# Attention and a switch feed-forward layer: routing from raw rows with arg max and counts reordered, and the end's full tiles activated from the bank

### What does this kernel compute?

```python
# x: 4096 tokens (2 batches x 2048) of 128 values, float32
x = x + attention(layernorm(x))        # 16 heads of 8; every score goes through a tanh
t = layernorm(x)                       # 4096 x 128
logits = t @ switch_w + switch_b       # 8 experts
route_prob = softmax(logits)
routes, p_max = argmax(route_prob), max(route_prob)
for e in range(8):                     # w1: 128 x 512, w2: 512 x 128
    h = gelu(t @ w1[e] + b1[e])        # tanh form
    y = h @ w2[e] + b2[e]
    out = where(routes == e, y, out)
x = x + out * p_max
```

### Which lines change?

The logits are computed from the transposed raw rows, and the norm is applied to them: times the reciprocal deviation, plus an offset made from the mean, the column sums of `switch_w` (a new small job `sums`) and the bias. The arg max is taken from the logits; the exponentials come from one tanh in place of two sigmoids. TensorE adds the counts of the tokens before into the same bank, with a second matmul that accumulates. At the end `add_bias` stands ahead of the last block, ScalarE writes the last chunk's normalised rows, tiles 16 and 17 are turned in the loop, the weights of tiles 18 and 19 are copied by ScalarE and not GpSimd, and the GELU of tiles 16 to 20 reads the bank with `b1` as its bias.

```diff
-    STAGED_EARLY = IN_LOOP + WORK_BUFS
+    STAGED_EARLY = IN_LOOP + 2
...
-            for x in range(IN_LOOP + 2, STAGED_EARLY):
-                stage_early(x)
 
             pool.wait_ge(pads_stored, 16 * (E + 1))
+            pool.wait_ge(last_rows, 1)
             store_rows(NCH - 1)
...
-                act.activation(sp_[:], lg[:], ACT.Sigmoid)
-                act.activation(sn_[:], lg[:], ACT.Sigmoid, scale=-1.0).then_inc(esig_ready, 1)
+                act.activation(th[:], lg[:], ACT.Tanh, scale=0.5).then_inc(esig_ready, 1)
...
+            def gelu_from_bank(x):
+
+                act.wait_ge(up_done, x - IN_LOOP + 1)
+                if x < IN_LOOP + 2:
+                    act.wait_ge(misc_free, misc_no["turn", x] + 1)
+                else:
+                    act.wait_ge(down_done, x - IN_LOOP - 1)
+                for f in range(FC):
+                    last = act.activation(fg[:, x % 2, f * P:(f + 1) * P], psum[:, 2 + x % 2, f * P:(f + 1) * P],
+                                          ACT.Gelu_apprx_tanh, bias=fb1[:, x % WORK_BUFS, f:f + 1])
+                last.then_inc(gelu_ready, 1)
...
+            act.activation(warm[:], iota_p[:], ACT.Gelu_apprx_tanh)
+            gelu_from_bank(IN_LOOP)
+            stage_late(IN_LOOP + 2)
+            gelu_from_bank(IN_LOOP + 1)
+            stage_late(IN_LOOP + 3)
+            act.wait_ge(mean_ready, NCH)
+            for t in range(TPC):
+                last = act.activation(rows[:, t, 0:D], rows[:, t, D:2 * D], ACT.Identity,
+                                      scale=rs[:, 0, OUT_ROWS + t:OUT_ROWS + t + 1], bias=mean_rs[:, t:t + 1])
+            last.then_inc(last_rows, 1)
             route_sigmoids(NCH - 1)
-
-            act.activation(warm[:], iota_p[:], ACT.Gelu_apprx_tanh)
...
-            for x in range(IN_LOOP, NT):
-                gelu_tile(x)
+            for x in range(IN_LOOP + 2, FULL):
+                gelu_from_bank(x)
                 if x + 2 == FULL:
                     act.wait_ge(sched_ready, 3)
-                if STAGED_EARLY <= x + 2 < NT:
+                stage_late(x + 2)
...
-                def logits():
+                def turned_rows():
                     full("lnt", c)
                     dve.tensor_copy(tt[:], misc).then_inc(misc_free, 1)
+
+                def offsets():
...
+                    dve.scalar_tensor_tensor(mean_rs[:], mv[:, at, 0], -1.0, rs[:, 0, at], ALU.mult,
+                                             ALU.mult).then_inc(mean_ready, 1)
+                    dve.wait_ge(mean_ready, c + 1)
+                    link(dve.tensor_tensor(lg_off[:], mean_rs[:].unsqueeze(2).to_broadcast([P, TPC, E]),
+                                           sw_sum[:].unsqueeze(1).to_broadcast([P, TPC, E]), ALU.mult))
+                    link(dve.tensor_tensor(lg_off[:], lg_off[:], swb[:].unsqueeze(1).to_broadcast([P, TPC, E]), ALU.add))
...
+                def logits():
                     full("logits", c)
                     dve.tensor_tensor(lg[:], misc[:, 0:TPC * E].rearrange("p (t e) -> p t e", e=E),
-                                      swb[:].unsqueeze(1).to_broadcast([P, TPC, E]), ALU.add).then_inc(misc_free, 1)
+                                      rs[:, 0, OUT_ROWS:OUT_ROWS + TPC].unsqueeze(2).to_broadcast([P, TPC, E]),
+                                      ALU.mult).then_inc(misc_free, 1)
                     dve.wait_ge(misc_free, misc_no["logits", c] + 1)
+                    link(dve.tensor_tensor(lg[:], lg[:], lg_off[:], ALU.add))
                     link(dve.tensor_reduce(lmax[:], lg[:], AX.X, ALU.max))
+                    link(dve.tensor_tensor(cand[:], lg[:], lmax[:].unsqueeze(2).to_broadcast([P, TPC, E]), ALU.is_ge))
...
-                    for t in range(TPC):
-
-                        dve.tensor_tensor(rank[:, 0, t, :], rank[:, 0, t, :], run[:], ALU.add)
-                        link(dve.tensor_tensor(run[:], run[:], rank[:, 1, t, :], ALU.add))
...
-            residual()
-            take_turned(IN_LOOP)
-            take_turned(IN_LOOP + 1)
-            logits()
-            add_b1(IN_LOOP)
-            routes()
-            add_b1(IN_LOOP + 1)
-            ranks()
-            take_turned(IN_LOOP + 2)
-            finish_tile(IN_LOOP)
-            schedule(run[:], FULL, NT)
...
+            residual()
+            turned_rows()
+            take_turned(IN_LOOP + 2)
+            offsets()
+            logits()
+            shares()
+            ranks()
+            take_turned(IN_LOOP + 3)
+            finish_tile(IN_LOOP)
+            finish_tile(IN_LOOP + 1)
+            take_turned(IN_LOOP + 4)
+            schedule(run[:], FULL, NT)
...
-                    pe.matmul(misc[:, 0:TPC * E], upper[:], oh, start=True, stop=True)
-                    pe.matmul(misc[:, TPC * E:2 * TPC * E], ones[:], oh, start=True, stop=True).then_inc(misc_full, 1)
+                    pe.matmul(misc[:, 0:(TPC + 1) * E], ones[:], before[:].rearrange("p t e -> p (t e)"),
+                              start=True, stop=False)
+                    pe.matmul(misc[:, 0:TPC * E], upper[:], onehot[:].rearrange("p t e -> p (t e)"),
+                              start=False, stop=True).then_inc(misc_full, 1)
...
+            up(IN_LOOP)
+            job("wo", NCH - 1)
             up(IN_LOOP + 1)
+            turn_rows(IN_LOOP + 2)
+            job("lnt", NCH - 1)
+            turn_rows(IN_LOOP + 3)
+            down(IN_LOOP)
+            job("logits", NCH - 1)
+            up(IN_LOOP + 2)
+            down(IN_LOOP + 1)
             job("rank", NCH - 1)
-            turn_rows(IN_LOOP + 2)
-            down(IN_LOOP)
...
+            up(IN_LOOP + 3)
+            turn_rows(IN_LOOP + 4)
+            for x in range(IN_LOOP + 2, FULL):
                 down(x)
-            up(FULL - 1)
-            down(FULL - 2)
-            down(FULL - 1)
+                if x + 2 < FULL:
+                    up(x + 2)
+                if IN_LOOP + 5 <= x + 3 < FULL:
+                    turn_rows(x + 3)
             turn_rows(FULL)
             turn_rows(FULL + 1)
             up(FULL)
```

More of the change, by code:

```diff
@@ L219, in build @@
         lmax = sb("lmax", [P, TPC])
-        sp_ = sb("sig_pos", [P, TPC, E])
-        sn_ = sb("sig_neg", [P, TPC, E])
+        lg_off = sb("lg_off", [P, TPC, E])
+        mean_rs = sb("mean_rs", [P, TPC])
+        th = sb("tanh", [P, TPC, E])
         ex = sb("ex", [P, TPC, E])
-        emax = sb("emax", [P, TPC])
         esum = sb("esum", [P, TPC])
@@ L227, in build @@
         onehot = sb("onehot", [P, TPC, E])
-        rank = sb("rank", [P, 2, TPC, E])
+        before = sb("before", [P, TPC + 1, E])
+        rank = sb("rank", [P, TPC, E])
         run = sb("run", [P, E])
@@ L347, in build @@
         act_turns = sem("act_turns")
+        mean_ready = sem("mean_ready")
+        last_rows = sem("last_rows")
         staged = sem("staged")
@@ L476, in _ @@
             assert made[0] == CONSTS
+            pool.memset(before[:, 0, :], 0.0).then_inc(tables_made, 1)
+            pool.iota(iota_below[:], pattern=[[1, E]], base=-E, channel_multiplier=0,
+                      allow_small_or_imprecise_dtypes=True).then_inc(tables_made, 1)
             pool.memset(pad_rows[:, 0:TOKEN], 0.0).then_inc(pads_made, 1)
@@ L638, in stage_late, with gelu_tile @@
                 act.activation(stage[:, r, :], experts[:, bass.ds(e * EW, EW)], ACT.Copy).then_inc(staged_late, 1)
-            route_sigmoids(NCH - 1)
-            act.activation(warm[:], iota_p[:], ACT.Gelu_apprx_tanh)
[L644 to L648, removed]
-            for x in range(IN_LOOP, NT):
-                gelu_tile(x)
+            def gelu_from_bank(x):
[8 more added lines that the diff above has]
+                last.then_inc(gelu_ready, 1)
+            def gelu_tile(x):
+                act.wait_ge(hidden_ready, x - FULL + 1)
+                act.wait_ge(down_done, x - IN_LOOP - 1)
+                act.activation(fg[:, x % 2, :], fh[:, x % 2, :], ACT.Gelu_apprx_tanh).then_inc(gelu_ready, 1)
+            act.activation(warm[:], iota_p[:], ACT.Gelu_apprx_tanh)
[8 more added lines that the diff above has]
+            last.then_inc(last_rows, 1)
+            route_sigmoids(NCH - 1)
+            for x in range(IN_LOOP + 2, FULL):
+                gelu_from_bank(x)
                 if x + 2 == FULL:
                     act.wait_ge(sched_ready, 3)
-                if STAGED_EARLY <= x + 2 < NT:
+                stage_late(x + 2)
+            for x in range(FULL, NT):
+                gelu_tile(x)
+                if x + 2 < NT:
                     stage_late(x + 2)
@@ L715, in normalise @@
                 for t in range(TPC):
-                    last = dve.tensor_scalar(dst[:, t, :], src[:, t, :], mv[:, t, 0:1], rs[:, 0, t:t + 1],
+                    last = dve.tensor_scalar(dst[:, t, :], src[:, t, :], mv[:, OUT_ROWS + t, 0:1],
+                                             rs[:, 0, OUT_ROWS + t:OUT_ROWS + t + 1],
```

(140 more changed lines are left out.)

65 lines of the change are left out of this document (27 added, 38 removed).

### Where does the old version spend its time?

One profiled execution on the slowest core, in us unless ns is written; L12 is line 12 of the kernel. 1 busy time (PEld: TensorE's weight loads), 2 busy tenths in 40 slices (PEclk: granted clock), 3 DMA queues, 4 the chain that ended last, 5 costly groups with the idle time before them and its releaser, 6 DMA issues.

```text
span 1063.1 us, 19023 instructions
## 1 busy us (share of the span) xinstructions
PE 937.3 (88%) x7513; PEld 307.4 (29%) x7513; DVE 412.6 (39%) x1292; ACT 977.1 (92%) x794; POOL 104.6 (10%) x147
## 2 busy tenths in 40 slices
PE   3898999998899989998899888899899989997695
PEld 3222322222122212221222212233232222232685
DVE  7465353632244205430533133123322235224664
ACT  1899999899999999999999999999999999996274
POOL 2000000001010000100010001111030101222243
PEclk8899999899999999999999999999999999999598
DMA  5200000000000000000200000100000001800121
GB/s 132 61 1 2 1 2 1 1 1 21 2 11 11 1 1 1 21 1 1 85 21 2 1 1 11 51 11 21 2 30 4 6 1 45 212 19 6 43 81 28
DMA packets 30935, 25.28 MB, mean 24 GB/s; under 512 B 8169, under 2 KB 28270, under 8 KB 30848
## 3 DMA queue, kind: packets, MB, share of 16 engines
q1 hardware_dynamic: 27632, 17.62, 6.3%
q0 software_dynamic: 2784, 6.33, 1.8%
q10 hardware_dynamic: 432, 0.13, 0.0%
HBM read 12.33 MB, written 12.20 MB: 23 GB/s over the span
## 4 chain that ended last, share of the span: by engine, by line
ACT 38%; issue 27%; PE 27%; DVE 6%; POOL 0%; ACTq 0%; DVEq 0%; POOLq 0%
ACT ring L605 36%; PE psum L1559 13%; PE psum L1541 5%; PE psum L1610 2%; PE psum L1619 2%; PE psum L1377 1%; DVE ft L926 1%; ACT work L617 1%; PE psum L1515 0%; PE psum L1389 0%; PE psum L1415 0%; PE psum L1477 0%; DVE work L736 0%; PE psum L1505 0%; DVE nt_b L674 0%
## 5 line engine op out<-in xcount | busy, mean ns | idle before, releaser
L605 ACT ACTIVATE ring<-psum 128x1536 f32<-128x1536 f32 (+1 forms) x683 | 927.6, 1646 | 13.4 <-PE psum L1541 13.2
L1559 PE MATMUL psum<-ring,vw 128*32 128x512 f32 x4096 | 548.9, 608 | 21.3 <-DVE ft L926 16.7
L1541 PE MATMUL psum<-qm,kw 32*128 32x512 f16 x2048 | 268.7, 388 | 58.8 <-ACT ring L605 57.6
L1541 PEld LDWEIGHTS psum<-qm,kw 32*128 32x128 f16 x2048 | 66.7, 91 | 516.9 <-ACT ring L605 491.4
L1559 PEld LDWEIGHTS psum<-ring,vw 128*32 128x32 f32 x4096 | 82.0, 108 | 140.4 <-issue 130.4
L926 DVE SCALAR_TENSOR_TENSOR ft<-psum,own_rows,ft 128x512 f32<-128x512 f32 x40 | 30.0, 751 | 165.6 <-PE psum L1559 165.5
L505 POOL DMA_INDIRECT out_dram<-fo,fr x39 | 38.0, 975 | 286.4 <-DVE fo L1069 286.1
L512 POOL COPY rows<-tok_i 128x4 int32<-128x4 int32 x8 | 2.0, 251 | 641.8 <-DVE slot_i L993 641.8
L1610 PE MATMUL psum<-work 128*128 128x128 f32 x184 | 29.6, 313 | 5.4 <-DVE work L1320 5.1
L648 ACT ACTIVATE work<-work 128x512 f32<-128x512 f32 x23 | 14.5, 629 | 20.9 <-DVE work L1312 20.8
L1076 DVE TENSOR_TENSOR work<-psum,work 128x512 f32<-128x512 f32 x16 | 11.1, 691 | 57.8 <-PE psum L1515 57.8
(11 more groups left out here) (185 smaller groups left out, 661.9 us busy)
## 6 DMA issues: line engine op xcount, KB each, us to landing
slot_rows<-pad_rows SPq DMA_DIRECT2D x8, 645.0 KB, 9.4
fr<-slot_rows SPq DMA_DIRECT2D x39, 129.0 KB, 2.1
xres<-in_L_attn_x_dram SPq DMA_DIRECT2D x8, 256.0 KB, 4.5
experts<-in_L_ffn_w_dram SPq DMA_DIRECT2D x8, 256.0 KB, 3.1
kw<-in_L_ffn_w_dram SPq DMA_DIRECT2D x8, 256.0 KB, 4.3
out_dram<-fo,fr POOLq DMA_INDIRECT x39, 2.2
experts<-in_L_ffn_b_dram SPq DMA_DIRECT2D x32, 0.5 KB, 2.5
experts<-in_L_ffn_b_dram SPq DMA_DIRECT2D x8, 64.0 KB, 3.1
```

The source lines that it names most:

```text
L605: act.activation(ring[:, r0:r0 + n, :], psum[:, b0:b0 + n, :], ACT.Sigmoid, scale=SHARP / SPLIT ** 2, bias=-SHARP * THRESHOLD).then_inc(si ...
L1541: last = pe.matmul(psum[:, u % BUFS * UNIT + t % UNIT, :], kw[rows_j, at:at + P], qm[rows_j, s % Q_SLOTS, g, :], start=True, stop=True, ti ...
L1559: last = pe.matmul(acc[QR * j:QR * (j + 1), :], vw[:, at:at + QR], ring[:, slot_of[q * HG + j], :], start=(q in block_of), stop=(q + 1 in ...
```

### How long did it take before?

| what | value |
|---|---|
| time, median of 3 | 1065.52 us |
| profiled execution, its own time | 1065.0 us |
| its span | 1063.1 us |
| ScalarE busy | 977.1 us, 92% |
| TensorE busy | 937.3 us, 88% |
| VectorE busy | 412.6 us, 39% |
| 800 to 975 us: ScalarE, TensorE, VectorE busy | 174.0, 161.6, 51.5 us; clock 1.00 |
| 975 to 997 us: the same | 3.1, 10.3, 16.3 us; clock 0.65 |
| 997 to 1015 us: the same | 5.7, 13.4, 11.6 us; clock 0.67 |
| 1015 to 1063 us: the same | 31.2, 36.7, 26.5 us; clock 0.94 |
| the schedule of tiles 21 to 38 on VectorE | 997.7 to 1003.1 us |
| an up projection (8 matmuls) from 1004.30 us, from 1017.17 us | 2.08 us, 1.13 us |

### What did the forecast say?

ScalarE was taken to bound the kernel until the last score sigmoid near 974 us, then a serial chain over the engines to 1012 us. Terms 7.5 + 1 - 2.5 = 6 us; predicted 1059.3 us, range 1056 to 1062.5.

### Faster or slower?

New time over old: 0.9925, so faster.

The changed kernel takes 1057.06 us (median of 4 runs, 1056.16 to 1057.89) against 1065.53 us (median of 4): the ratio is 0.9925, with a 95% interval of 0.991 to 0.994.

What follows compares the result with a forecast made beforehand.

Steps and rivals of the forecast that it cites:

- The sum: Whole kernel: 7.5 us from turning the first remaining row tile earlier, plus 1 in the loop, minus 2.5 for slow matmuls: 6.
- The chain to the slots: After the last score sigmoid: shorter serial work over residual, statistics and routing puts the slots near 991.5 us instead of 996.9.
- The schedule: Behind the slots at the end: about 5.5 us long, ending near 1000 us; first row fetch moves there from 1005.2.
- The first row tile: At the end: turned when the last full tile's down projection ends, near 1004.5 us instead of 1012.0, 7.5 us earlier.
- ScalarE's 8.7 us gap: Between tiles 17 and 18 at the end: it closes, since tile 18's activation stands ahead of the schedule.
- The low clock in front of the tail: TensorE idles before the remaining row tiles; first up projections take 2.1 us, not 1.1, giving back 2 to 3 us.
- The loop: Until about 974 us: one small ScalarE table function fewer in each of seven chunks, together worth about 1 us.
- the term put at nothing: Other routing work in the loop: no gain or loss counted, as it lies on VectorE, idle more than half the time.
- The strongest rival: Seven chunks: tanh outside the sigmoid's table costs two loads each, 18 us, ending near 1077; slower by over 0.2%: chance 0.05.

### Why was the prediction right, and where it missed?

**The outcome.** Forecast were 1059.3 us with a range of 1056 to 1062.5; measured were 1057.06 us, against 1065.53 before: faster by 0.75%. The main cause is the stretch between the last score sigmoid and the first tile made of the last chunk's rows: it fell from 37.96 to 28.35 us. Some 5.6 us of that are a shorter routing chain (the schedule ends 23.5 us behind the last sigmoid and not 29.1), and 4.0 us are full tiles that no longer queue behind the schedule (the turn follows it by 4.9 us and not 8.9). With the new routing and the old end the profiled span ended 5.5 us earlier, counted from the last sigmoid; with the new end and the old routing 2.5 us earlier; with both 8.7 us.

**The sum: its total is in part luck.** The forecast added 7.5 us for an earlier first row tile and 1 us for the loop, and took off 2.5 us for a low clock behind it: 6 us (from 1065.5 that is 1059.5, not the 1059.3 it states). In the profiled executions the three terms were 9.6, -1.5 and -0.9 us, together 7.2 (the medians of the times differ by 8.5). They missed by +2.1, -2.5 and +1.6 us, so the errors partly cancel.

**The chain to the slots: right, and undersized.** The forecast had them near 991.5 us; they stood at 990.8, though the sigmoids ended 1.5 us late. Counted from the last sigmoid the gain is 7.6 us (22.8 to 15.2) where 5.4 was forecast. By pieces of the two traces: last sigmoid to the residual's end 6.1 to 4.8 us, from there to the logits less their maximum 9.8 to 6.7, from there to the one-hot 4.0 to 0.6, and from there to the slots 2.9 to 3.2. The two large ones are the second, with the transposes beside the statistics and the normalisations off the path, and the third. In the third the arg max no longer waits for ScalarE's sigmoids and the reciprocal, and the forecast did not name the other half: before, VectorE stood 1.27 us for tile 16's up projection and then added its bias (0.69 us), so that the reciprocal began at 991.84, 1.5 us behind the sigmoids' end. With the old routing and the new end that piece was 2.7 us, with the new routing and the old end 0.6. In the first piece the gate product took 1.64 us beside GpSimd's weight copies and 0.69 without them. The output projection took 1.61 us, most of it at the lower clock (granted 0.64), and now 1.13 at the full clock; why the clock is still full there is not shown, as it is with the old end put back too. Moving the bias addition (1.76 us, then 0.69) can have given little by itself: before, it ended at 979.38 us and the output projection at 979.41. On the slow VectorE operations the Trainium skill agrees, "GPSIMD Engine Reference", section 1: GpSimd shares its SBUF interfaces with VectorE, and VectorE instructions with two SBUF inputs contend for them.

**The schedule: near, with a wait not named.** Forecast near 1000, measured 999.1 us. The forecast's own terms do not give its number: slots at 991.5, the 0.8 us of before and 5.4 us of schedule end at 997.8. The 7.6 us gained at the slots are 5.6 at the schedule's end, because VectorE now finishes tiles 16 and 17 and waits for tile 20's turned rows first: 2.9 us between slots and schedule where 0.8 was.

**The first row tile: right.** It was forecast to wait for the last full tile, whose GELU stands behind the schedule and one weight staging, until about 1004.5; it was turned at 1003.94. With that GELU moved ahead of the wait the turn waited for the rows' fetch and came 2 us earlier. ScalarE's 8.7 us gap closed in front of tile 18 as forecast, though one of 5.1 us opened in front of the staging.

**The low clock in front of the tail: right in kind, too large.** The granted clock was 0.50 from 1004 to 1008 us, and the first two up projections took 3.78 us together, where they took 2.05 before at the full clock. But from the first turn to the end only 0.9 us were lost, and not 2 to 3. Before, TensorE did not stand fully busy there either (1.25, 1.56 and 1.75 of each 2 us from 1012 to 1018 us), so part of the slower matmuls fell into gaps that the start of the tiles' pipeline had anyway.

**The loop: the step that failed.** One table function fewer for each of seven chunks was to give about 1 us, and the rest of the routing there was put at nothing, since VectorE idles more than half the time. The profiled execution lost 1.5 us there. At equal points of the two traces, six of the seven chunks together gained 0.4 us (from 0.04 us behind the kernel before at 207.5 us to 0.09 ahead at 455.5, and from 1.80 behind at 570 to 1.52 behind at 962), and the fourth alone lost 1.9. So the saving exists and was over-sized: with that chunk's arg max put back, in the execution whose clock fell at neither place, the seven gained 0.5 us. A likely reason, not tested by itself, is in the rows. In the changed kernel VectorE's logits were ready only as the sigmoid ahead ended, or just before (243.99 us at the first chunk, where that sigmoid ended at 243.95), and the tanh started 0.04 us behind them; with the old routing and the same tanh it started at 243.30, 0.23 us before the sigmoid ahead of it ended, and five chunks without a fall of the clock gained 0.11 us each on average. What failed outright was the term put at nothing. The change put one chunk's arg max in front of the block, VectorE's reading of the value products that frees TensorE's accumulator. TensorE then stood for 1.42 us and not 0.61, its granted clock fell to half near 531 us, and ScalarE, the engine that bounds the loop, idled 1.7 us. With the arg max put back behind that block alone, the two profiles had no fall there, and the medians were 1055.8 and, beside the changed kernel's 1057.5 on the same chip, 1055.9 us. The intervals overlap, so the effect on the time is not shown.

**The strongest rival** (a table load around every tanh in the loop, 18 us) did not come about: the changed kernel's trace has two table loads, as before, one at the start and one behind the last score sigmoid. That agrees with the Trainium skill, "ScalarE: Activation LUTs", "Table sets: the hidden batching unit", where tanh belongs to the sigmoid's set. The last chunk's tanh, between two GELUs, had none either.

### What carries over to other kernels?

At the end of a kernel count from the last event of the bounding stage (here the last score sigmoid): stretches counted so repeated within 0.1 us between executions (15.2, 23.5 and 28.4 us to the slots, the schedule and the turn in four traces with the same end), while whole times scattered by several. Stages that follow each other, as the schedule and the full tiles behind it do here, can be shortened one by one and nearly add: 5.6 and 4.3 us alone at the first row tile's turn, 9.6 together. Past the turn that is no longer so (with the new end alone 2.5 of its 4.3 us reached the end of the span): TensorE then starts the last tiles at the lower clock, with 3.78 us for the first two up projections and not 2.05. And an instruction moved earlier on an engine with slack can still delay the one behind it that frees a buffer: look at what each moved group now stands in front of.

### What was not expected of the hardware?

TensorE's granted clock fell from full (2.4 GHz) to half (1.2 GHz) near 531 us, at a standstill of only 1.42 us in a stream that was otherwise busy, and stayed there for about 3 us (mean 0.66 from 530 to 535 us). With the same standstill the clock stayed full in one of four profiles, and with one of 0.61 us at the same place it stayed full in four of four. A shorter standstill is no safeguard either: near 337 us TensorE stands for 0.70 us in all eight profiles, and in two of them the clock fell there too (mean 0.66 and 0.71 from 335 to 340 us; the same eight matmuls took 1.94 and not 1.06 us, and ScalarE idled 1.3 us). What decides between the executions is not shown. At 531 us ScalarE idled 1.7 us with the fall and 0.48 without it. Near 190 us seven of eight profiles have a fall (clock about 0.50 from 190 to 195 us, ScalarE idle 2.74 us in one wait), and the one without it (clock 1.00, 1.65 us) ended its loop earliest, at 971.84 us. Much of the scatter between executions is probably of this kind; that was not counted.

On ScalarE a small activation started before the long one ahead of it had ended, also where the function changed and no table was loaded between: behind a score sigmoid the tanh started 0.23 us early where its input had long been ready (243.30 against 243.53), and 0.09 us early or 0.07 late where it had to wait for its input. The two sigmoids that stood in its place started 0.12 us apart.
